# Quantized FFN of a fused transformer kernel: eight of sixteen rows find the products' maximum on absolute values in one operation, and make the signed products later

### What is the reference?

```python
def act_qdq(x):
    qmax = 2.0 ** (ACT_BITS - 1) - 1.0
    scale = jnp.maximum(jnp.max(jnp.abs(x)) / qmax, 1e-12)
    return jnp.clip(jnp.round(x / scale), -qmax - 1.0, qmax) * scale
...
x = act_qdq(x)
up = act_qdq(x @ lpbq_dequant(w_up).T)
gate = act_qdq(x @ lpbq_dequant(w_gate).T)
sig = fixed_qdq_u16(jax.nn.sigmoid(gate))
gate = act_qdq(gate * sig)
o = act_qdq(gate * up)
return o @ lpbq_dequant(w_down).T
```

### What does the change do?

In the rows 2 to 9 (`LATE`) ScalarE makes the int16 tiles of absolute values, and one VectorE operation multiplies them and leaves the largest product of the row; the products themselves go to a scratch tile. The other rows keep the product and the maximum as two operations. The rows are taken in the order `ORDER`, which alternates the two kinds, and in three rows (`OWN`) VectorE makes the int16 tile of `U` instead of ScalarE. Once all maxima are found, ScalarE makes the signed tiles of the late rows again, VectorE multiplies them one row ahead of the row being rounded, ScalarE scales the products to int16 (`OI`), and VectorE clips them to the tile that TensorE reads. The two loops over sixteen rows are unrolled; the tiles `OT`, `OI`, `G2` and `UI` get other places in `XIT`. The weights of the first two experts wait until the last late row's `G` has been read.

```diff
@@ -193,9 +193,11 @@
         SG = tiles(F3, 0)
         SI = tiles(F3, 2, U16)
         GI = tiles(F3, 3, I16)
-        OT = view(HALF, 2, FT, P)
-        G2 = tiles(XIT, 2, I16)
-        UI = tiles(XIT, 3, I16)
+        OT = XIT[:, 512:2048].rearrange("p (u f n) -> p u f n", u=2, f=FT)
+        OI = XIT[:, 0:FT * P // 2].bitcast(I16).rearrange("p (f n) -> p f n", f=FT)
+        G2 = XIT[:, 2560:3328].bitcast(I16).rearrange("p (u f n) -> p u f n", u=2, f=FT)
+        UI = XIT[:, 3328:4096].bitcast(I16).rearrange("p (u f n) -> p u f n", u=2, f=FT)
         XITv = XIT[:, :].rearrange("p (k n) -> p k n", k=KD)
         PR = view(0, 2, NH1, P)
         PT = view(4096, 2, NH1, P)
@@ -301,6 +303,11 @@
         WB = 3 * 48 // NB
         W1 = NB - 4
 
+        LATE = range(2, 10)
+        ORDER = (0, 2, 1, 3, 10, 4, 11, 5, 12, 6, 13, 7, 14, 8, 15, 9)
+        OWN = (1, 11, 13)
         def W_b(b):
 
             return WN[:, :, :].rearrange("p m (k c) -> p (m k) c", c=BLK)[:, cols(b, WB), :]
@@ -365,7 +372,7 @@
 
             def weights_in(e, u, h):
                 if isinstance(e, int) and e < 2:
-                    sp.wait_ge(s["gm_ready"], 4)
+                    sp.wait_ge(s["g2_again"], len(LATE))
                 free_after(sp, s["h_done"], e, NFT)
                 sp.dma_start(WI[:, u], A["L1_ffn_wi"][bass.ds(e, 1)].squeeze(0).rearrange("(k p) f -> p k f", p=P)).then_inc(s[f"wi_in{u}"], 16)
 
@@ -663,14 +670,39 @@
             act.wait_ge(s["sc_up"], 1)
 
 
-            def up_int(b, u, h):
-                free_after(act, s["prod"], b)
-                nc.scalar.activation(UI[:, u], F_b(U, b), ACT.Copy, scale=sc[:, 6:7]).then_inc(s["u_int"], 1)
-            def g2_int(b, u, h):
-                free_after(act, s["prod"], b)
-                nc.scalar.activation(G2[:, u], F_b(G, b), ACT.Copy, scale=sc[:, 10:11]).then_inc(s["g2_int"], 1)
-            steps(act, NB, [(up_int, 0), (g2_int, 0)])
+            def up_int(i, b, u):
+                free_after(act, s["prod"], i)
+                nc.scalar.activation(UI[:, u], F_b(U, b), ACT.Abs if b in LATE else ACT.Copy, scale=sc[:, 6:7]).then_inc(s["u_int"], 1)
+            def g2_int(i, b, u):
+                free_after(act, s["prod"], i)
+                nc.scalar.activation(G2[:, u], F_b(G, b), ACT.Abs if b in LATE else ACT.Copy, scale=sc[:, 10:11]).then_inc(s["g2_int"], 1)
+            for i, b in enumerate(ORDER):
+                if b not in OWN:
+                    up_int(i, b, i % 2)
+                g2_int(i, b, i % 2)
+            def again(n, u):
+                act.wait_ge(s["prod"], NB)
+                if n >= 2:
+                    act.wait_ge(s["prod_again"], n - 1)
+                nc.scalar.activation(G2[:, u], F_b(G, LATE[n]), ACT.Copy, scale=sc[:, 10:11]).then_inc(s["g2_again"], 1)
+                nc.scalar.activation(UI[:, u], F_b(U, LATE[n]), ACT.Copy, scale=sc[:, 6:7]).then_inc(s["u_again"], 1)
+            def o_late(n):
+                act.wait_ge(s["prod_again"], n + 1)
+                if n >= 1:
+                    act.wait_ge(s["oi_ready"], LATE[n])
+                nc.scalar.activation(OI[:, :, :], F_b(U, LATE[n]), ACT.Copy, scale=sc[:, 13:14]).then_inc(s["o_int"], 1)
+            again(0, 0)
+            again(1, 1)
+            act.wait_ge(s["sc_out"], 1)
+            for n in range(len(LATE)):
+                o_late(n)
+                if n + 2 < len(LATE):
+                    again(n + 2, n % 2)
             def xt_copy(p):
                 act.wait_ge(s["c_tr"], p + 1)
                 c = p // 2
@@ -1090,16 +1122,33 @@
             link(V_.tensor_scalar(sc[:, 10:11], sc[:, 16:17], sc[:, 14:15], None, ALU.mult))
             V_.tensor_scalar(sc[:, 6:7], sc[:, 8:9], sc[:, 0:1], None, ALU.mult).then_inc(s["sc_up"], 1)
 
-            def product(b, u, h):
-                dve.wait_ge(s["g2_int"], b + 1)
-                dve.wait_ge(s["u_int"], b + 1)
-                V_.tensor_tensor(F_b(U, b), UI[:, u], G2[:, u], ALU.mult).then_inc(s["prod"], 1)
-            def product_max(b, u, h):
-                dve.wait_ge(s["prod"], b + 1)
+            def own_up(i, b, u):
+                free_after(dve, s["prod"], i)
+                V_.tensor_scalar(UI[:, u], F_b(U, b), sc[:, 6:7], None, ALU.mult).then_inc(s["u_own"], 1)
+            def product(i, b, u):
+                dve.wait_ge(s["g2_int"], i + 1)
+                if b in OWN:
+                    dve.wait_ge(s["u_own"], OWN.index(b) + 1)
+                else:
+                    dve.wait_ge(s["u_int"], sum(r not in OWN for r in ORDER[0:i + 1]))
+                if b in LATE:
+                    V_.tensor_tensor_reduce(OT[:, u], UI[:, u], G2[:, u], 1.0, 0.0, ALU.mult, ALU.max, am[:, 0, cols(b, 1)]).then_inc(s["prod"], 1)
+                else:
+                    V_.tensor_tensor(F_b(U, b), UI[:, u], G2[:, u], ALU.mult).then_inc(s["prod"], 1)
+            def product_max(i, b):
+                dve.wait_ge(s["prod"], i + 1)
                 V_.tensor_reduce(am[:, 0, cols(b, 1)], F_b(U, b), AX.XY, ALU.max, apply_absolute_value=True).then_inc(s["prod_max"], 1)
-            steps(dve, NB, [(product_max, 1), (product, 0)])
-            dve.wait_ge(s["prod_max"], NB)
+            for i, b in enumerate(ORDER):
+                if b in OWN:
+                    own_up(i, b, i % 2)
+                product(i, b, i % 2)
+                if i >= 1 and ORDER[i - 1] not in LATE:
+                    product_max(i - 1, ORDER[i - 1])
+            dve.wait_ge(s["prod"], NB)
+            dve.wait_ge(s["prod_max"], NB - len(LATE))
             V_.tensor_reduce(gm[:, 0:1], am[:, 0, 0:NB], AX.X, ALU.max).then_inc(s["gm_ready"], 1)
             global_max(3, 1)
 
@@ -1107,13 +1156,25 @@
             link(V_.tensor_scalar(sc[:, 18:19], ps[5][:, 256:257], sc[:, 17:18], 1.0 / QMAX, ALU.mult, ALU.mult))
             link(V_.tensor_scalar(sc[:, 18:19], sc[:, 18:19], TINY, None, ALU.max))
             link(V_.reciprocal(sc[:, 19:20], sc[:, 18:19]))
-            link(V_.tensor_scalar(sc[:, 13:14], sc[:, 19:20], sc[:, 17:18], None, ALU.mult))
-            def o_int(b, u):
+            V_.tensor_scalar(sc[:, 13:14], sc[:, 19:20], sc[:, 17:18], None, ALU.mult).then_inc(s["sc_out"], 1)
+            dve.wait_ge(s["sc_out"], 1)
+            def o_int(b, u, n):
                 V_.tensor_scalar(F_b(U, b), F_b(U, b), sc[:, 13:14], ROUND, ALU.mult, ALU.add).then_inc(s["offset"], 1)
-                dve.wait_ge(s["offset"], 4 + b + 1)
+                dve.wait_ge(s["offset"], 4 + n + 1)
                 free_after(dve, s["down_done"], b)
                 V_.tensor_scalar(OT[:, u], F_b(U, b), -ROUND, QMAX, ALU.add, ALU.min).then_inc(s["oi_ready"], 1)
+            def product_again(n, u):
+                dve.wait_ge(s["g2_again"], n + 1)
+                dve.wait_ge(s["u_again"], n + 1)
+                V_.tensor_tensor(F_b(U, LATE[n]), UI[:, u], G2[:, u], ALU.mult).then_inc(s["prod_again"], 1)
+            def o_kept(b, u, n):
+                dve.wait_ge(s["o_int"], n + 1)
+                free_after(dve, s["down_done"], b)
+                V_.tensor_scalar(OT[:, u], OI[:, :, :], QMAX, None, ALU.min).then_inc(s["oi_ready"], 1)
 
             def residual(b, u):
                 dve.wait_ge(s["down_done"], b + 1)
@@ -1131,8 +1192,12 @@
             V_.tensor_scalar(bq[:, :], bq[:, :], 0.25, None, ALU.mult)
 
             for t in range(NB + 2):
-                if t < NB:
-                    o_int(t, t % 2)
+                if t + 1 in LATE:
+                    product_again(LATE.index(t + 1), LATE.index(t + 1) % 2)
+                if t in LATE:
+                    o_kept(t, t % 2, LATE.index(t))
+                elif t < NB:
+                    o_int(t, t % 2, t - sum(r < t for r in LATE))
                 if 1 <= t < NB + 1:
                     residual(t - 1, (t - 1) % 2)
                 if t >= 2:
```

### Where does the old version spend its time?

How to read it: one execution, slowest core, us unless ns; L and a number is a source line. 1 busy time by engine, 2 the same in 40 slices (tenths; PEclk the granted TensorE clock), 3 DMA queues, 4 the chain that set the end, 5 groups by cost and what they waited for, 6 DMA issues and landing times.

```text
span 620.0 us, 9446 instructions
## 1 busy us (share of the span) xinstructions
PE 520.9 (84%) x3298; PEld 368.2 (59%) x3298; DVE 391.9 (63%) x943; ACT 289.9 (47%) x557; POOL 152.7 (25%) x218
## 2 busy tenths in 40 slices
PE   0869999799899700599999999998499999999994
PEld 0548866644344300487757677776366777777673
DVE  5665689845479979868789799986623322233101
ACT  1526668723399958400258788884021122212220
POOL 2705535000000000000223223211114445344531
PEclk9969999999999955699999999999599999999998
DMA  7900000000000000250000011015105354444410
GB/s 226 294 0 2 1 2 1 2 0 1 0 0 0 1 0 1 77 195 1 1 1 1 2 35 36 2 36 168 16 23 189 118 196 135 164 147 156 132 43 21
DMA packets 31993, 37.57 MB, mean 61 GB/s; under 512 B 8656, under 2 KB 27728, under 8 KB 31952
## 3 DMA queue, kind: packets, MB, share of 16 engines
q1 hardware_dynamic: 28880, 29.07, 14.4%
q0 software_dynamic: 3072, 7.95, 4.4%
HBM read 30.14 MB, written 6.88 MB: 60 GB/s over the span
## 4 chain that ended last, share of the span: by engine, by line
PE 61%; DVE 22%; issue 7%; ACT 6%; DMA 1%; SPq 1%; DVEq 1%; POOLq 0%; POOL 0%; ACTq 0%
PE pA L1814 11%; PE pB L1832 9%; PE pC L1544 6%; DVE rm L1178 5%; PE pA L1506 4%; PE pC L1506 3%; PE pB L1506 3%; PE pA L1576 3%; DVE arena L1187 3%; ACT arena L585 2%; PE pC L1418 2%; DVE arena L1096 2%; PE pC L1825 2%; PE pB L1329 2%; PE pA L1399 1%
## 5 line engine op out<-in xcount | busy, mean ns | idle before, releaser
L464 POOL TENSOR_TENSOR arena<-KT,par 128x256 f32<-128x256 f32 x32 | 19.0, 614 | 263.2 <-DVE arena L1116 200.5
L1814 PE MATMUL pA<-arena 128*128 128x320 f32 x256 | 74.1, 438 | 0.9 <-ACT arena L780 0.9
L787 ACT ACTIVATE arena<-pA 128x320 f32<-128x320 f32 x64 | 28.0, 437 | 71.8 <-PE pA L1814 71.8
L1832 PE MATMUL pB<-arena 128*128 128x256 f32 x256 | 59.3, 385 | 0.0
L1814 PEld LDWEIGHTS pA<-arena 128*128 128x128 f32 x256 | 47.4, 190 | 19.4 <-issue 1.1
L1832 PEld LDWEIGHTS pB<-arena 128*128 128x128 f32 x256 | 47.4, 190 | 9.4 <-issue 3.1
L1029 DVE TENSOR_REDUCE am<-arena 128x1 f32<-128x512 f32 (+1 forms) x48 | 32.0, 680 | 22.5 <-ACT arena L622 22.5
L1544 PE MATMUL pC<-wdnT,arena 128*128 128x256 f32 x192 | 42.9, 381 | 1.8 <-DVE arena L1116 1.8
L1544 PEld LDWEIGHTS pC<-wdnT,arena 128*128 128x128 f32 x192 | 36.0, 190 | 7.8 <-DVE arena L1116 2.8
L1582 PE MATMUL pC<-ident,arena 128*128 128x128 f32 x256 | 37.7, 279 | 2.7 <-DVE arena L1172 1.2
L1329 PE MATMUL pB<-ident 128*128 128x128 f32 x80 | 14.0, 353 | 30.2 <-DVE arena L1096 30.2
(11 more groups left out here) (311 smaller groups left out, 1118.1 us busy)
## 6 DMA issues: line engine op xcount, KB each, us to landing
arena<-in_L_ffn_wi SPq DMA_DIRECT2D x8, 1024.0 KB, 5.4
arena<-in_L_ffn_wo SPq DMA_DIRECT2D x8, 1024.0 KB, 5.9
X<-in_x SPq DMA_DIRECT2D x4, 512.0 KB, 6.0
arena<-in_ctx SPq DMA_DIRECT2D x4, 512.0 KB, 5.8
out<-X SPq DMA_DIRECT2D x4, 512.0 KB, 3.0
token_rows<-arena SPq DMA_DIRECT2D x4, 512.0 KB, 6.6
arena<-in_L_ffn_w_up SPq DMA_DIRECT2D x1, 768.0 KB, 9.2
arena<-in_L_ffn_w_gate SPq DMA_DIRECT2D x1, 768.0 KB, 10.6
```

Source lines behind the costliest of these rows:

```text
L1814: last = mm(ps[2 + f % 2][:, 0:ROWS], WI[:, u, k, f * P:(f + 1) * P], XET[:, u, k, :], start=(k == 0), stop=(k == KD - 1))
L1832: last = mm(ps[4 + c][:, 0:D], HT[:, u, f, c * P:(c + 1) * P], WO[:, u, f, :], start=(f == 0), stop=(f == NFT - 1))
```

### What were the times without the change?

| | us |
|---|---|
| median of 3 runs | 620.23 (619.76 to 620.68) |
| profiled execution | 621.77, span 620.0 |
| TensorE busy | 520.9 (84% of the span) |
| VectorE busy | 391.9 (63%) |
| ScalarE busy | 289.9 (47%) |
| GpSimd busy | 152.7 (25%) |
| stretch 224.00 to 258.70: TensorE, VectorE, ScalarE busy | 4.69, 30.54, 27.73 of 34.70; granted TensorE clock 0.50 |
| stretch 263.10 to 289.60: TensorE, VectorE, ScalarE busy | 26.14, 18.63, 0.42 of 26.50; granted TensorE clock 1.00 |

### What happened to the run time?

The edit hardly moved the run time (-0.47%).

The changed kernel took 616.87 us (median of 8 runs, 616.62 to 618.8) against 620.45 us of the kernel before in the same rounds; the ratio is 0.9953, 95% interval 0.9941 to 0.9966, so about 2.9 us faster (the two medians by themselves lie 3.6 us apart). The profiled executions took 617.63 us (span 615.9) and 621.77 us (span 620.0).

The account below looks back on a forecast made before the run. The prediction took TensorE's busy-work, released by the fourteenth product, as the bound ahead of the down products; only that product's 2.4 us come through, the rest hidden: 620.2 - 2.4 = 617.8 us, 80% range 615.8 to 621.2 us.

Parts of the forecast that it names:

- 7.6 us: Products' stage: VectorE time saved by fusing product and maximum in eight rows, 8 x 0.95 us.
- moved conversions: Products' stage: three integer copies move from ScalarE to VectorE at about 0.6 us, 1.8 us back on VectorE.
- fourteenth product: Products' stage on VectorE: releases TensorE's busy-work; claimed about 2.4 us earlier, the gain that comes through.
- busy-work: TensorE ahead of the down products: 5.46 us, released by the fourteenth product, claimed to bound the step more clearly.
- price of the fused operation: VectorE in the products' stage: taken as one plain product, 0.95 us, an estimate.
- last maximum: End of the products' stage on VectorE: the maxima claimed ready about 2.9 us earlier, not bounding the step.
- row of the kernel before: Products' stage: one product and one maximum on VectorE, 0.95 us each, claimed to set the pace at 1.90 us.
- each engine waits for the other: Products' stage: with two buffers ScalarE (29 copies, up to 26.7 us) and VectorE (about 24.6 us) wait for each other.
- three operations of VectorE after the fourteenth product: End of the products' stage: three instead of four and a half, so the busy-work bounds the step more clearly.
- signed products beside the down products: Down rows of 2.59 us: a 0.95 us product replaces a 0.60 us scaling, leaving VectorE about 0.3 us idle.
- ScalarE's three copies: Each down row: about 2.6 us with their overlap, claimed just hidden beside TensorE's 2.59 us.
- expert weights: Weight loads: claimed to start later but to be needed far later; no cost given.

### Why was the prediction right, and where its sizes were off?

**The main cause.** The prediction was that the fused operation takes the time of one product, saves VectorE 7.6 us in the stage of the products, and that only 2.4 us of this reach the end of the kernel. The kernel became 2.9 us faster (ratio 0.9953, 617.8 us forecast, 616.87 us measured), all of it ahead of the down products, whose first starts 34.49 us after the stage's first integer copy instead of 37.45 us. The cause is the fused operation: with it taken apart into product and maximum, and all else of the change kept, the kernel took 620.08 us (ratio 0.9998, 0.9980 to 1.0015) and the first down product came 2.37 of those 2.96 us later. So the unrolled loops, the new places of the tiles and the moved conversions do not bring the gain by themselves. The strongest rival was the new order of VectorE's operations, which issues the next product ahead of a row's maximum, since that order alone, in the kernel before, brought 2.85 us (617.42 us). It falls for the changed kernel: with the old order put back there and the fused operation kept, the first down product came another 1.14 us earlier (616.43 us).

**The same gain without the fusion.** The two gains do not add up; each takes away the same limit, VectorE's 1.96 us a row. The kernel before with the new order alone has its fourteenth product as early as the changed kernel: TensorE's busy-work (fourteen rounds of an identity product, 28 matmuls in the trace), which that product releases, starts 25.29 us after the first copy, beside 25.26 us. Taken apart, with the new order and the three moved conversions, it starts at 27.45 us. The 2.16 us between the two kernels without fusion are three conversions on VectorE of 0.72 us from start to start (the two also differ in the order of the rows and in the loop), so what the fusion wins in the changed kernel is about what its moved conversions would have cost. Without the conversions the fused kernel starts its busy-work at 24.37 us, 0.9 us ahead of the new order alone.

**The price of the fused operation** was an estimate, one plain product of 0.95 us. It measured 0.956 us, and 0.08 us for bringing out its maximum.

**The size that was off: the fourteenth product.** The prediction had it 2.4 us earlier; it came 3.1 us earlier. The last maximum, forecast 2.9 us earlier, came 3.7 us earlier. The mis-sized term is the row of the kernel before, put at 1.90 us as two operations of 0.95 us. It took 1.96 us on average: a maximum that waits for the product directly ahead of it starts 0.98 to 1.14 us after it, and the next product about 0.87 us after the maximum. Thirteen rows lie between the first and the fourteenth product, and 13 x 0.06 us is 0.8 us, about the 0.7 us that the forecast lacked. For the changed kernel the same kind of sum fits, as an estimate: with 0.95 us from start to start on VectorE, and ScalarE's copies 0.83 us apart as in the trace, its fourteenth product is due 25.0 us after the first copy, and it came after 25.1 us. There the operations that start closer together mostly gain time that VectorE then waits for ScalarE. The rows read from the trace ahead of the prediction give busy times, not distances between starts, and so do not show the longer row.

**Where the rest of the 7.6 us went.** The prediction said that with two buffers each engine waits for the other. That was right: VectorE idled 3.4 us ahead of the fused operations, and ScalarE 2.7 us for free buffers. With a third buffer for each of the two integer tiles the fourteenth product came 2.9 us earlier still, and the kernel took 614.59 us (ratio 0.9906).

**The busy-work as the bound.** The prediction said that the busy-work released by the fourteenth product, and not the last maximum, sets the next step. In the changed kernel the last maximum was done at 253.65 us, the busy-work ended at 254.97 us, and the transpose of the maxima started at 254.80 us (the ends of matmuls in the trace are modelled). With ten rounds of busy-work instead of fourteen the first down product came 0.94 us earlier in the profile. One count was wrong: the prediction had three operations of VectorE after the fourteenth product instead of four and a half; they are four instead of five, and the last maximum was done 4.30 us after the busy-work's start, where it was 4.85 us in the kernel before. The bound holds all the same. Of the 3.12 us that the fourteenth product gained, 0.16 us went to a longer busy-work (5.62 us, before 5.46 us).

**The moved conversions.** The prediction charged 1.8 us of VectorE's time to the three integer copies that it takes over from ScalarE (measured 3 x 0.61 us). Without them the fourteenth product came only 0.9 us earlier, as VectorE then waits longer for ScalarE ahead of the fused operations (4.9 us instead of 3.4 us). The first down product came 0.48 us earlier, as the busy-work took 6.03 us in that profile, and the time did not move (616.85 us).

**The signed products beside the down products.** The prediction said hidden, with about 0.3 us of VectorE's slack left per row. The slack measured 0.44 us, the row still took 2.59 us by TensorE, and the first nine rows took 23.59 us before and after. ScalarE's three copies were hidden with nothing to spare: from 268.90 to 276.67 us they follow each other without idle time, three in 2.59 us. The second operation of the late rows takes 0.55 us from int16, no more than the 0.56 us from float. The expert weights, requested 17 us later in the profile, cost nothing that the end of the span shows: from the first down product on, it took 357.3 us with the change and 356.9 us before, and all the kernels measured, which fetch early or late, lie between 356.6 and 357.4 us.

### What carries over to other kernels?

Before fusing two operations on a busy engine, look at the starts and not only at the durations: if the second waits directly on the first, putting an independent operation between them can bring as much as the fusion, here 2.85 us for one line. After a fusion ask what paces the stage next; here it was the hand-off through two buffers, and a third one was worth about as much again as the change (2.9 us at the fourteenth product, beside 3.1 us). Busy-work that is meant to keep TensorE's clock up has a length, and once the stage ahead of it gets shorter it can end last: in the profile fourteen rounds cost 0.94 us that ten did not.

### What was not expected of the hardware?

**A wait on the operation directly ahead costs VectorE time.** Over 128 x 768 elements, independent operations of 0.95 us start 0.86 to 0.87 us apart, so they overlap. A maximum that waits for the semaphore of the product directly ahead, whose result it reads, starts 0.98 to 1.00 us after it in straight code and 1.08 to 1.14 us after it in the loop of the kernel before. The changed kernel with the maximum put ahead again, which is straight code, shows both distances:

```profile
234.24 0.96 DVE L1139 TENSOR_TENSOR arena<-XIT 128x768 f32<-128x768 int16 x1
...
235.24 0.95 DVE L1143 TENSOR_REDUCE am<-arena 128x1 f32<-128x768 f32 x1
...
236.11 0.95 DVE L1137 CUSTOM_DVE_ANT_0 XIT<-XIT 128x768 f32<-128x768 int16 x1
```

The Trainium skill, "VectorE: DVE Perf Modes", section "The DRAIN you can't avoid", reports eight copies taking the same time with a semaphore after each as with one after the last, and says that a next operation that is not held starts earlier. The trace agrees with the second (0.87 us from start to start at 0.95 us each); on the first the measurement here differs, and it decides: the wait cost 0.1 to 0.3 us each time. The Trainium skill, "VectorE: DVE Perf Modes", section "Two Vector instructions with no wait between them", says that an operation that also writes out its accumulator is two instructions; the trace agrees, with the 0.08 us of the second one behind each fused operation.

**The same busy-work has no fixed length.** Twenty-eight matmuls of the identity took 5.46 us before, 5.62 us after, 4.94 us with three buffers and 6.08 us with the old order put back in the changed kernel. The windows of the kernel before (columns: window: us, busy us of PE, PEld, DVE, ACT and POOL, granted TensorE clock, DMA share, GB/s) show why it varies:

```profile
257.00:258.00 1.00, 1.00 (x7) 1.00 (x7) 0.96 (x2) 0.00 (x0) 0.00 (x0) 0.50 0.00 0
258.00:259.00 1.00, 1.00 (x9) 1.00 (x9) 0.83 (x2) 0.00 (x0) 0.00 (x0) 0.79 0.00 0
```

and those of the changed kernel:

```profile
252.30:253.30 1.00, 1.00 (x6) 1.00 (x6) 1.00 (x3) 0.76 (x1) 0.00 (x0) 0.50 0.00 0
253.30:254.30 1.00, 1.00 (x8) 1.00 (x7) 0.24 (x2) 1.00 (x3) 0.00 (x0) 0.61 0.00 0
```

After 30.19 and 27.07 us without work TensorE runs at 0.50, the lower of its two levels (1.2 of 2.4 GHz), and the granted clock rises during the busy-work in both, but not at the same point of it. The more of the busy-work runs at the lower level, the longer it takes. What fixes that point was not tried.
